# Last feed-forward of a four-layer block: segments by bitwise and on the offset input, GpSimd left out, outputs stored per batch

## The chip, the cores and the metric

One core of one Trainium2 chip runs the whole program. The metric is the device time of one execution in microseconds; three executions of the kernel before are given. A profile of one execution, with a trace of each engine's instructions, stands beside them.

## The reference, cut to what matters

The block is attention, mixture-of-experts feed-forward, a second attention and a last feed-forward, each with a layernorm ahead and a residual behind, on x of 16 batches, 112 tokens and 256 features. The change lies in the last feed-forward alone:

```python
def pwlin_gelu_basic(x, mantissa_bits_in, mantissa_bits_out):
    xq = float2fix(x, mantissa_bits_in)           # round to multiples of 1/256
    y = jnp.interp(xq, _PWL_X, _PWL_Y)            # 33 points of exact GELU on [-4, 4]
    y = jnp.where(xq > 4.0, xq, jnp.where(xq < -4.0, jnp.float32(0.0), y))
    return float2fix(y, mantissa_bits_out)
h = jnp.einsum('bsd,df->bsf', x, w1) + b1          # 256 -> 1024
h = float2fix(h, MANT_BITS)
h = pwlin_gelu_basic(h, MANT_BITS, MANT_BITS)
h = float2fix(h, MANT_BITS)
out = jnp.einsum('bsf,fd->bsd', h, w2) + b2        # 1024 -> 256
return float2fix(out, MANT_BITS)
```

## The kernel before, in words

The program is written by hand: each engine has its own in-order list of instructions, and semaphores join them. The last feed-forward is `ffn1`. Its 1792 tokens are cut into 4 chunks of 448 (4 batches of 112), its 1024 hidden features into 8 groups of 128, so there are 32 tiles of 128x448, numbered n. For each tile TensorE forms the hidden values in PSUM (`up`, 6 matmuls: products of fp16 high and low halves), ScalarE and VectorE apply the rounding and the piecewise-linear GELU, and the result is split into high and low halves for the second product (`down`, 12 matmuls in each of TensorE's turns, two turns for one batch).

The piecewise GELU of a tile goes through: `hidden` (ScalarE: bias and scale), `rounded` (VectorE: rounded to 1/256 by adding 1.5*2^23/256, and clipped below), `clipped` (VectorE: clipped above, offset taken off), `segment` (VectorE: the segment's left end), `distance` (VectorE), two `Gelu` activations at the segment's two ends (ScalarE, `ends`), `over` (ScalarE: what lies beyond 4), `rise` (GpSimd: right minus left), `part` (VectorE: distance times rise), `line` (GpSimd: plus left), `total` (VectorE: rounds and adds `over`), `hi` (ScalarE) and `lo` (VectorE). That makes 7 VectorE, 5 ScalarE and 2 GpSimd instructions of 128x448 for each tile.

The order of work is a software pipeline, a loop over steps n in each engine's list: VectorE's step n works on tile n and finishes tiles n-2, n-3 and n-5. The tiles in between are held in 4 (some in 6) buffers. TensorE's turn n does `up` of tile n and `down` number n-LAG, where LAG is FT + LAST + 1 = 8 + 5 + 1 = 14; the first `down` of a chunk waits for `h_lo` of all the chunk's 8 tiles. `up` can run 4 PSUM banks ahead. After two `down` turns a batch's output leaves PSUM through VectorE (`output`: scale and bias, then rounding) and is added to the residual stream `xs` by GpSimd. `finish` then stores all of `xs` (1792 KB) by one transfer in a block of its own.

Of the kernel before, what the change touches and what calls it, by code (L numbers as in the profile page):

```python
# [22 lines left out]
F16 = mybir.dt.float16  # L23
ACT = mybir.ActivationFunctionType
# [48 lines left out]
SEG_ROUND = 1.5 * 2.0 ** 23 * SEG  # L73
TABLE_END = 4.0
# [36 lines left out]
def build(nc, x, ctx, w, out, layers=4):  # L111
    with ExitStack() as stack:
# [21 lines left out]
        if layers >= 4:  # L134
            ffn1(g, "ln3")
# [43 lines left out]
def finish(g):  # L179

    s_out = g.sem("out_stored")
# [1812 lines left out]
def ffn1(g, ln):  # L1994
# [3 lines left out]
    with ExitStack() as here:  # L1998
# [10 lines left out]
        names = ("up", "hidden", "rounded", "clipped", "seg", "left", "right", "frac", "rise", "part", "over", "y",  # L2009
                 "sum", "h_hi", "h_lo", "down", "out", "out_r", "added")  # L2010
        s = {n: g.sem("f_" + n) for n in names}
        BUFS, LONG = 4, 6
        tile = lambda n, bufs: [sbuf(g, here, f"f_{n}{i}", [P, CW]) for i in range(bufs)]
        t_in, t_c, t_seg, t_left, t_right, t_frac = (tile(n, BUFS) for n in ("in", "c", "seg", "left", "right", "frac"))
        t_round, t_over, t_sum = tile("round", BUFS), tile("over", LONG), tile("sum", LONG)
        H_BUFS = 3
        hh = [pair(g, here, f"f_h{u}", [P, FT, CW]) for u in range(H_BUFS)]
        out_n = [sbuf(g, here, f"f_out{i}", [NQ, D]) for i in range(2)]
        UP_BANKS, DOWN_BANKS = 4, 4
        LAST = 5  # L2020
        LAG = FT + LAST + 1

        with g.block() as block:
            @block.tensor
# [41 lines left out]

            @block.scalar
            def _(act):
# [7 lines left out]
                def over(n):  # L2076
                    act.wait_ge(s["rounded"], n + 1)
                    wait(act, s["sum"], n - LONG + 1)

                    nc.scalar.activation(t_over[n % LONG][:, :], t_round[n % BUFS][:, :], ACT.Relu,  # L2080
                                         bias=-(ROUND + TABLE_END)).then_inc(s["over"], 1)

                def ends(n):
                    i = n % BUFS
                    act.wait_ge(s["seg"], n + 1)
                    wait(act, s["y"], n - BUFS + 1)

                    nc.scalar.activation(t_left[i][:, :], t_seg[i][:, :], ACT.Gelu, bias=-SEG_ROUND).then_inc(s["left"], 1)
                    nc.scalar.activation(t_right[i][:, :], t_seg[i][:, :], ACT.Gelu,  # L2089
                                         bias=SEG - SEG_ROUND).then_inc(s["right"], 1)  # L2090

                def hi(n):
                    c, f = tiles[n]
                    act.wait_ge(s["sum"], n + 1)
                    if f == 0:
                        wait(act, s["down"], CB * (c - H_BUFS + 1))
                    nc.scalar.activation(hh[c % H_BUFS][0][:, f, :], t_sum[n % LONG][:, :], ACT.Identity,
                                         bias=-ROUND).then_inc(s["h_hi"], 1)

                split_hi(act)  # L2100
                for n in steps:
                    if in_work(n):
                        hidden(n)
                    if in_work(n - 1):
                        ends(n - 1)
                        over(n - 1)
                    if in_work(n - 4):
                        hi(n - 4)

            @block.gpsimd  # L2110
            def _(pool):
                def rise(n):
                    i = n % BUFS
                    pool.wait_ge(s["right"], n + 1)
                    nc.gpsimd.tensor_tensor(t_right[i][:, :], t_right[i][:, :], t_left[i][:, :],  # L2115
                                            ALU.subtract).then_inc(s["rise"], 1)

                def line(n):
                    i = n % BUFS
                    pool.wait_ge(s["part"], n + 1)  # L2120
                    nc.gpsimd.tensor_tensor(t_frac[i][:, :], t_frac[i][:, :], t_left[i][:, :], ALU.add).then_inc(s["y"], 1)  # L2121

                def output(b):
                    pool.wait_ge(s["out_r"], b + 1)
                    nc.gpsimd.tensor_tensor(xs[:, b, :], out_n[b % 2][:, :], xs[:, b, :], ALU.add).then_inc(s["added"], 1)

                outputs = 0
                for n in steps:
                    if in_work(n - 2):
                        line(n - 2)  # L2130
                    if in_work(n - 1):
                        rise(n - 1)
                    while outputs < min(BATCH, (n - 1 - LAG) // 2):
                        output(outputs)
                        outputs += 1
                while outputs < BATCH:
                    output(outputs)
                    outputs += 1
                pool.wait_ge(s["added"], BATCH)

            @block.vector
            def _(dve):
                v = nc.vector

                def rounded(n):
                    i = n % BUFS
                    dve.wait_ge(s["hidden"], n + 1)
                    wait(dve, s["clipped"], n - BUFS + 1)
                    wait(dve, s["over"], n - BUFS + 1)

                    v.tensor_scalar(t_round[i][:, :], t_in[i][:, :], ROUND, ROUND - TABLE_END, ALU.add,  # L2151
                                    ALU.max).then_inc(s["rounded"], 1)

                def clipped(n):
                    i = n % BUFS
                    dve.wait_ge(s["rounded"], n + 1)
                    wait(dve, s["frac"], n - BUFS + 1)
                    v.tensor_scalar(t_c[i][:, :], t_round[i][:, :], ROUND + TABLE_END, ROUND, ALU.min, ALU.subtract).then_inc(s["clipped"], 1)  # L2158

                def segment(n):  # L2160
                    i = n % BUFS
                    dve.wait_ge(s["clipped"], n + 1)
                    wait(dve, s["right"], n - BUFS + 1)

                    v.tensor_scalar(t_seg[i][:, :], t_c[i][:, :], (SEG - FIX) / 2, SEG_ROUND, ALU.subtract,  # L2165
                                    ALU.add).then_inc(s["seg"], 1)

                def distance(n):
                    i = n % BUFS
                    dve.wait_ge(s["seg"], n + 1)  # L2170
                    wait(dve, s["sum"], n - BUFS + 1)

                    v.scalar_tensor_tensor(t_frac[i][:, :], t_seg[i][:, :], SEG_ROUND, t_c[i][:, :], ALU.subtract,  # L2173
                                           ALU.subtract).then_inc(s["frac"], 1)

                def part(n):
                    i = n % BUFS
                    dve.wait_ge(s["frac"], n + 1)
                    dve.wait_ge(s["rise"], n + 1)
                    v.scalar_tensor_tensor(t_frac[i][:, :], t_frac[i][:, :], -1.0 / SEG, t_right[i][:, :], ALU.mult,  # L2180
                                           ALU.mult).then_inc(s["part"], 1)

                def total(n):
# [83 lines left out]
```

## Time and profile before

| | us |
|---|---|
| median of three executions | 1949.26 |
| lowest and highest | 1947.01, 1954.13 |
| span of the profiled execution, first to last instruction | 1942.6 |
| last feed-forward, from its first `up` matmul to the end of the span | 1742.95 to 1942.6 |

The device time of the profiled execution itself is not among what was recorded; its span is, and the median of the three executions lies 6.7 us above that span, which holds the launch and the end of the program. Busy time counts an engine's instructions where they overlap only once. A timeline row gives the start, the duration and the instruction; since each engine's instructions overlap a little, what one of them costs in a full queue is the distance from its start to the next one's start, called its pitch below.

### The profile page before, as it was taken

To read this page: it belongs to the slowest core of one execution; us is meant where nothing else is said; L and a number is where in the kernel's file an instruction comes from. 1 tells how busy PE (TensorE), PEld (TensorE's weight loads), DVE (VectorE), ACT (ScalarE), POOL (GpSimd) and SP (SyncE) were. 2 spreads that over 40 slices of the span, in tenths; PEclk is the share of its full clock that TensorE was granted. 3 is DMA by queue.
4 is the path that set the end of the run, shared out by engine and by line. 5 is a ranking of instruction groups with operands and counts; after the bars stand their busy time and mean duration, and the time that the engine had idled before them with its cause. 6 is when DMAs were issued, how large, how long until landed. Compare 5 with 4: busy or idle time off the path is not lost. (4 is left out here: it accounts for less than half of the span.)

```text
span 1942.6 us, 38560 instructions
## 1 busy us (share of the span) xinstructions
PE 1483.2 (76%) x12848; PEld 1195.8 (62%) x12849; DVE 1220.5 (63%) x2154; ACT 1007.3 (52%) x2308; POOL 393.2 (20%) x321
## 2 busy tenths in 40 slices
PE   4788876896348688888805999999999999964455
PEld 4467744775337667777703777777777777741344
DVE  5768755785656422222246777777777777659985
ACT  3566535664147444444404666666666666635441
POOL 1434324352261000000062000000000000005664
PEclk9878876876559889999956999999999999966777
DMA  4000010000355310011025223232223322210001
GB/s 138 17 10 25 17 64 17 22 21 9 120 174 174 107 42 32 30 32 32 30 82 148 57 51 64 62 73 50 50 59 65 72 51 42 42 46 1 1 1 38
DMA packets 111473, 105.03 MB, mean 54 GB/s; under 512 B 40277, under 2 KB 99794, under 8 KB 110754
## 3 DMA queue, kind: packets, MB, share of 16 engines
q1 hardware_dynamic: 108290, 96.36, 18.8%
q0 software_dynamic: 3072, 7.34, 1.2%
q8 instruction: 51, 0.84, 0.2%
q14 instruction: 60, 0.49, 0.1%
HBM read 50.74 MB, written 14.68 MB: 34 GB/s over the span
## 5 line engine op out<-in xcount | busy, mean ns | idle before, releaser
L739 DVE TENSOR_TENSOR a0h_pp_lo<-a0h_p,a0h_pp_hi 125x896 f16<-125x896 f32 x96 | 160.4, 1688 | 64.8 <-ACT a0h_pp_hi L825 64.5
L1764 PE MATMUL psum<-ident,a_p 112*125 112x112 f32 x768 | 143.5, 296 | 36.7 <-DVE a_pT_lo L1920 31.6
L1867 ACT ACTIVATE a_pT_hi<-psum 125x336 f16<-125x336 f32 x256 | 115.2, 450 | 107.6 <-PE psum L1764 106.7
L1494 DVE TENSOR_TENSOR m_h_lo<-m_xn,m_h_hi 128x512 f16<-128x512 f32 x70 | 48.5, 692 | 184.3 <-ACT m_h_hi L1432 184.3
L1920 DVE TENSOR_TENSOR a_pT_lo<-psum,a_pT_hi 125x336 f16<-125x336 f32 x256 | 129.6, 506 | 49.1 <-ACT a_pT_hi L1867 47.8
L1425 ACT ACTIVATE m_xn<-psum,m_b 128x128 f32<-128x128 f32 x280 | 79.8, 368 | 150.9 <-PE psum L1360 148.1
L1859 ACT ACTIVATE a_p<-psum,a_max 112x375 f32<-112x375 f32 x256 | 145.2, 567 | 5.9 <-issue 5.6
L1676 POOL TENSOR_TENSOR a_base<-xs,a_bo 112x256 f32<-112x256 f32 x16 | 13.6, 851 | 602.9 <-DVE xs L1947 602.9
L1779 PE MATMUL psum<-a_v_hi,a_pT_lo 125*112 125x64 f16 x768 | 135.6, 217 | 0.0
L1779 PE MATMUL psum<-a_v_lo,a_pT_hi 125*112 125x64 f16 x768 | 135.0, 216 | 0.0
L1779 PE MATMUL psum<-a_v_hi,a_pT_hi 125*112 125x64 f16 x768 | 131.1, 211 | 3.7 <-DVE a_on L1929 3.5
L821 ACT ACTIVATE a0h_p<-psum 125x896 f32<-125x896 f32 x96 | 87.4, 910 | 86.6 <-PE psum L913 52.4
L1764 PEld LDWEIGHTS psum<-ident,a_p 112*125 112x125 f32 x768 | 104.8, 189 | 42.3 <-issue 35.8
L1915 DVE TENSOR_REDUCE a_max<-psum 112x2 f32<-112x750 f32 x128 | 118.7, 928 | 0.0
L1779 PEld LDWEIGHTS psum<-a_v_hi,a_pT_hi 125*112 125x112 f16 x768 | 101.4, 132 | 25.9 <-DVE a_on L1929 7.0
L1297 POOL DMA_INDIRECT m_xn<-m_outs,m_pos x32 | 29.9, 934 | 393.5 <-DMA m_outs<-m_out 384.0
L927 PEld LDWEIGHTS psum<-a0h_vb,a0h_pp_hi 125*112 125x112 f16 x768 | 104.4, 158 | 7.9 <-issue 4.5
L927 PE MATMUL psum<-a0h_vb,a0h_pp_hi 125*112 125x33 f16 x768 | 105.8, 218 | 4.4 <-DVE a0h_on L750 4.4
L1779 PEld LDWEIGHTS psum<-a_v_lo,a_pT_hi 125*112 125x112 f16 x768 | 102.1, 133 | 10.6
L927 PE MATMUL psum<-a0h_vb,a0h_pp_lo 125*112 125x17 f16 x768 | 106.8, 212 | 0.0
L927 PEld LDWEIGHTS psum<-a0h_vb,a0h_pp_lo 125*112 125x112 f16 x768 | 102.5, 159 | 3.6 <-issue 1.4
L1360 PE MATMUL psum<-m_xbT_hi,m_w_hi 128*128 128x128 f16 x560 | 92.0, 228 | 15.8 <-issue 8.2
(310 smaller groups left out, 4992.5 us busy)
## 6 DMA issues: line engine op xcount, KB each, us to landing
a_kd<-a_kT_hi SPq DMA_DIRECT2D x128, 187.5 KB, 4.1
m_raw<-m_w_in SPq DMA_DIRECT2D x36, 512.0 KB, 4.0
a0h_vb<-a_v SPq DMA_DIRECT2D x16, 386.7 KB
a0kv_ctx<-ctx_in SPq DMA_DIRECT2D x16, 375.0 KB, 7.4
a_ctx<-ctx_in SPq DMA_DIRECT2D x16, 375.0 KB, 4.0
m_rows<-zeros SPq DMA_DIRECT2D x1, 4480.0 KB, 18.2
m_xn<-m_rows SPq DMA_DIRECT2D x35, 128.0 KB, 2.0
m_outs<-m_out SPq DMA_DIRECT2D x35, 128.0 KB, 1.7
```

Source lines behind the costliest of these rows:

```text
L739: v.tensor_tensor(unit_parts(pp[u], 1, k), pf[k % 2][:, :].rearrange("p (h q) -> p h q", q=NQ), unit_parts(pp[u], 0, k), ALU.subtract).the ...
L821: nc.scalar.activation(pf[k % 2][:, :].rearrange("p (i c) -> p i c", i=2), psum[0:KW, 2 * (k % 2):2 * (k % 2) + 2, 0:UC], ACT.Exp, scale=H ...
L927: last = nc.tensor.matmul(ps_o[:, h // HALF_H, h % HALF_H, 0:cols], p[:, t, h, :], vb[u][:, t, h * VC:h * VC + cols], start=n == 0, stop=n ...
L1360: last = nc.tensor.matmul(psum[:, 2 * u + half, (f % HALF_F) * P:(f % HALF_F + 1) * P], w1_part(wt, e, k, f), xbT[u][x][:, k, :], start=i ...
L1425: last = nc.scalar.activation(br[half][:, f * P:(f + 1) * P], psum[:, 2 * u + half, f * P:(f + 1) * P], ACT.Relu, bias=m.b1[:, e, half * H ...
L1494: v.tensor_tensor(hh[u][1][:, fs, 0:P], br[half].rearrange("p (f t) -> p f t", t=P), hh[u][0][:, fs, 0:P], ALU.subtract).then_inc(s["b_lo" ...
L1764: last = nc.tensor.transpose(ps_pt[:, t * NQ:(t + 1) * NQ], pf[h % P_BUFS][:, t * KW:(t + 1) * KW], g.ident[0:NQ, 0:NQ])
L1779: last = nc.tensor.matmul(ps_o[:, h % HALF_H, :], p[:, t * NQ:(t + 1) * NQ], v[:, t, h * HD1:(h + 1) * HD1], start=i == 0, stop=i == 3 * K ...
L1859: nc.scalar.activation(pf[h % P_BUFS][:, :], psum[0:NQ, h % 4, 0:NK], ACT.Exp, bias=neg_max[h // 2 % 4][:, h % 2:h % 2 + 1], accum_out=sum ...
L1867: nc.scalar.activation(pT[h % 2][0][:, :], ps_pt, ACT.Copy).then_inc(s["p_hi"], 1)
L1915: v.tensor_reduce(neg_max[h // 2 % 4][:, :], psum[0:NQ, first:first + 2, 0:NK], AX.X, ALU.max, negate=True).then_inc(s["max"], 1)
L1920: v.tensor_tensor(pT[h % 2][1][:, :], ps_pt, pT[h % 2][0][:, :], ALU.subtract).then_inc(s["p_lo"], 1)
```

## The change

The tile's arithmetic is rewritten. The input is rounded as before by adding the offset ROUND = 1.5*2^23/256, but nothing is clipped, and the offset is left on. In that form the low 6 bits of the pattern are the distance inside a segment of 64 steps, and the rest is the segment's left end, so two bitwise ands on the int32 view give both. The activations take the offset off by their bias. `rise` and `line` are done by VectorE. The rounding of the result is done by a ScalarE instruction (`sum`), and `over` is gone, so a tile has 7 VectorE, 5 ScalarE and no GpSimd instructions. The software pipeline is shorter: LAST is 3 (it was 5), so LAG is 12. A batch's output is one VectorE instruction out of PSUM, one on ScalarE (`out_r`, adds ROUND) and one on VectorE (`added`, takes ROUND off and adds `xs`), the last of them one batch later. SyncE stores each batch (112 KB) as soon as it is added; `finish` only waits for the 16 stores.

```diff
-            sp.dma_start(g.out, g.xs[:, :, :]).then_inc(s_out, 16)
-            sp.wait_ge(s_out, 16)
+            sp.wait_ge(g.s_out, 16 * BATCH)
...
-        LAST = 5
+        LAST = 3
         LAG = FT + LAST + 1
...
+            @block.sync
+            def _(sp):
+                for b in range(BATCH):
+                    sp.wait_ge(s["added"], b + 1)
+                    sp.dma_start(g.out[:, b, :], xs[:, b, :]).then_inc(g.s_out, 16)
...
+            def outputs_by(n):
+                return max(0, min(BATCH, (n - LAG) // 2))
...
                 def ends(n):
+                    act.wait_ge(s["left"], n + 1)
                     wait(act, s["y"], n - BUFS + 1)
+                    nc.scalar.activation(t_left[i][:, :], t_seg[i][:, :], ACT.Gelu, bias=-ROUND)
                     nc.scalar.activation(t_right[i][:, :], t_seg[i][:, :], ACT.Gelu,
+                                         bias=SEG - ROUND).then_inc(s["ends"], 1)
                 def hi(n):
+                    act.wait_ge(s["y"], n + 1)
+                    wait(act, s["h_lo"], n - BUFS + 1)
+                    nc.scalar.activation(t_sum[i][:, :], t_y[i][:, :], ACT.Identity, bias=ROUND).then_inc(s["sum"], 1)
                     act.wait_ge(s["sum"], n + 1)
...
+                def output(b):
+                    act.wait_ge(s["out"], b + 1)
+                    wait(act, s["added"], b - 1)
+                    nc.scalar.activation(out_r[b % 2][:, :], out_n[b % 2][:, :], ACT.Identity,
+                                         bias=ROUND).then_inc(s["out_r"], 1)
+                hidden(0)
                 for n in steps:
                     if in_work(n):
+                        ends(n)
+                    if in_work(n + 1):
+                        hidden(n + 1)
                     if in_work(n - 1):
+                        hi(n - 1)
+                    for b in range(outputs_by(n - 1), outputs_by(n)):
+                        output(b)
...
+                def segment(n):
                     i = n % BUFS
                     dve.wait_ge(s["hidden"], n + 1)
+                    v.tensor_scalar(t_r[i][:, :], t_in[i][:, :], ROUND, None, ALU.add).then_inc(s["rounded"], 1)
+                    dve.wait_ge(s["rounded"], n + 1)
+                    wait(dve, s["ends"], n - BUFS + 1)
+                    r = t_r[i][:, :].bitcast(I32)
+                    v.tensor_scalar(t_seg[i][:, :].bitcast(I32), r, -SEG_STEPS, None, ALU.bitwise_and).then_inc(s["left"], 1)
+                    wait(dve, s["part"], n - BUFS + 1)
+                    v.tensor_scalar(t_dist[i][:, :], r, SEG_STEPS - 1, None, ALU.bitwise_and).then_inc(s["part_of"], 1)
+                def rise(n):
+                    dve.wait_ge(s["ends"], n + 1)
+                    v.tensor_tensor(t_right[i][:, :], t_right[i][:, :], t_left[i][:, :], ALU.subtract).then_inc(s["rise"], 1)
                 def part(n):
                     dve.wait_ge(s["rise"], n + 1)
+                    dve.wait_ge(s["part_of"], n + 1)
+                    v.scalar_tensor_tensor(t_right[i][:, :], t_dist[i][:, :], 1.0 / SEG_STEPS, t_right[i][:, :],
+                                           ALU.mult, ALU.mult).then_inc(s["part"], 1)
+                def line(n):
+                    dve.wait_ge(s["part"], n + 1)
+                    wait(dve, s["sum"], n - BUFS + 1)
+                    v.tensor_tensor(t_y[i][:, :], t_right[i][:, :], t_left[i][:, :], ALU.add).then_inc(s["y"], 1)
...
+                def added(b):
+                    dve.wait_ge(s["out_r"], b + 1)
+                    v.scalar_tensor_tensor(xs[:, b, :], out_r[b % 2][:, :], ROUND, xs[:, b, :], ALU.subtract,
+                                           ALU.add).then_inc(s["added"], 1)
...
                 for n in steps:
                     if in_work(n):
                         segment(n)
+                    if in_work(n - 1):
+                        rise(n - 1)
+                    if in_work(n - 3):
+                        lo(n - 3)
+                    if in_work(n - 1):
+                        part(n - 1)
+                        line(n - 1)
+                    for b in range(outputs_by(n - 1), outputs_by(n)):
+                        output(b)
+                        if b > 0:
+                            added(b - 1)
+                for b in range(outputs_by(steps[-1]), BATCH):
+                    output(b)
+                    if b > 0:
+                        added(b - 1)
+                added(BATCH - 1)
```

## Rows read from the trace of the kernel before

**Rows 1.** The page of the kernel before, its first line.

```profile
span 1942.6 us, 38560 instructions
```

**Rows 2.** Busy us (instructions) of PE, PEld, DVE, ACT, POOL; PEclk; DMA; by stretch.

```profile
1743.00:1823.00 80.00, 46.91 (x214) 25.16 (x215) 76.91 (x109) 41.34 (x81) 41.13 (x31) 0.67 0.00 1
1823.00:1919.00 96.00, 39.82 (x268) 31.12 (x265) 78.21 (x138) 40.26 (x81) 66.44 (x43) 0.73 0.00 1
```

**Rows 3.** Groups of instructions by line, last feed-forward.

```profile
L2121 POOL TENSOR_TENSOR f_frac<-f_frac,f_left 128x448 f32<-128x448 f32 x32 | 56.6, 1769 | 59.0 <-DVE f_frac L2180 59.0
L2115 POOL TENSOR_TENSOR f_right<-f_right,f_left 128x448 f32<-128x448 f32 x32 | 44.6, 1392 | 53.7 <-ACT f_right L2089 53.7
L2188 DVE SCALAR_TENSOR_TENSOR f_sum<-f_frac,f_over 128x448 f32<-128x448 f32 x32 | 39.8, 1244 | 0.0
...
L2165 DVE TENSOR_SCALAR f_seg<-f_c 128x448 f32<-128x448 f32 x32 | 32.7, 1020 | 0.1
...
L2088 ACT ACTIVATE f_left<-f_seg 128x448 f32<-128x448 f32 x32 | 18.4, 576 | 80.7 <-DVE f_seg L2165 80.7
```

**Rows 4.** Timeline: start, duration, instruction; two stretches of VectorE and GpSimd.

```profile
1780.48 1.55 DVE L2188 SCALAR_TENSOR_TENSOR f_sum<-f_frac,f_over 128x448 f32<-128x448 f32 x1
...
1825.25 3.42 POOL L2121 TENSOR_TENSOR f_frac<-f_frac,f_left 128x448 f32<-128x448 f32 x1 [2.90 <-DVE f_frac L2180]
1825.39 0.62 DVE L2188 SCALAR_TENSOR_TENSOR f_sum<-f_frac,f_over 128x448 f32<-128x448 f32 x1
...
1825.92 0.39 DVE L2165 TENSOR_SCALAR f_seg<-f_c 128x448 f32<-128x448 f32 x1
...
1826.22 0.61 DVE L2194 SCALAR_TENSOR_TENSOR f_h_lo<-f_sum,f_h_hi 128x448 f16<-128x448 f32 x1
```

**Rows 5.** Timeline of the stage's first tile on ScalarE and VectorE.

```profile
1745.41 0.63 ACT L2073 ACTIVATE f_in<-psum,f_b 128x448 f32<-128x448 f32 x1 [3.12 <-PE psum L2033]
...
1746.08 0.39 DVE L2151 TENSOR_SCALAR f_round<-f_in 128x448 f32<-128x448 f32 x1 [0.98 <-ACT f_in L2073]
...
1746.51 0.39 DVE L2158 TENSOR_SCALAR f_c<-f_round 128x448 f32<-128x448 f32 x1
...
1748.31 1.28 ACT L2088 ACT_TABLE_LOAD   x1
...
1749.60 0.58 ACT L2088 ACTIVATE f_left<-f_seg 128x448 f32<-128x448 f32 x1
...
1750.08 0.56 ACT L2089 ACTIVATE f_right<-f_seg 128x448 f32<-128x448 f32 x1
```

**Rows 6.** Two slices of 2.5 us; columns as in the stretches above.

```profile
1827.50:1830.00 2.50, 0.00 (x0) 0.00 (x0) 0.33 (x2) 1.34 (x3) 2.50 (x3) 0.91 0.00 0
...
1892.50:1895.00 2.50, 2.50 (x12) 1.77 (x11) 2.50 (x7) 1.29 (x4) 1.81 (x1) 0.62 0.00 0
```

**Rows 7.** Timeline of TensorE, start of its last run of matmuls.

```profile
1919.28 0.42 PE L2050 MATMUL psum<-f_w_lo,f_h_hi 128*112 128x256 f16 x1
1919.49 0.42 PE L2050 MATMUL psum<-f_w_hi,f_h_lo 128*112 128x256 f16 x1
```

**Rows 8.** Chain that ended last: start, us, what; then the timeline behind it.

```profile
1919.05 13.63 PE psum L2050 x96
...
1932.71 0.42 DVE L2201 SCALAR_TENSOR_TENSOR f_out<-psum,f_b 112x256 f32<-112x256 f32 x1 [1.87 <-PE psum L2050]
...
1933.54 0.72 POOL L2125 TENSOR_TENSOR xs<-f_out,xs 112x256 f32<-112x256 f32 x1 [1.89 <-DVE f_out L2204]
1934.66 0.34 SPq L185 DMA_DIRECT2D out<-xs  x1
```

**Rows 9.** Transfers: issues, KB of each, us from issue to landing.

```profile
m_xn<-m_rows SPq DMA_DIRECT2D x35, 128.0 KB, 2.0
m_outs<-m_out SPq DMA_DIRECT2D x35, 128.0 KB, 1.7
...
out<-xs SPq DMA_DIRECT2D x1, 1792.0 KB, 7.5
```

More of the change, by code:

```diff
@@ L23 @@
 F16 = mybir.dt.float16
+I32 = mybir.dt.int32
 ACT = mybir.ActivationFunctionType
@@ L2008, in ffn1 @@
                      [(raw1[:, :, :], [t[:, :, :] for t in w1]), (raw2[:, :, :], [t[:, :, :] for t in w2])])
-        names = ("up", "hidden", "rounded", "clipped", "seg", "left", "right", "frac", "rise", "part", "over", "y",
-                 "sum", "h_hi", "h_lo", "down", "out", "out_r", "added")
+        names = ("up", "hidden", "rounded", "left", "part_of", "ends", "rise", "part", "y", "sum", "h_hi", "h_lo",
+                 "down", "out", "out_r", "added")
         s = {n: g.sem("f_" + n) for n in names}
[L2012 to L2015, printed above, removed]
+        BUFS = 4
+        tile = lambda n, dt=F32: [sbuf(g, here, f"f_{n}{i}", [P, CW], dt) for i in range(BUFS)]
+        t_in, t_r, t_left, t_right, t_y, t_sum = (tile(n) for n in ("in", "r", "left", "right", "y", "sum"))
+        t_seg, t_dist = tile("seg"), tile("dist", I32)
         H_BUFS = 3
@@ L2018, in ffn1 @@
         out_n = [sbuf(g, here, f"f_out{i}", [NQ, D]) for i in range(2)]
+        out_r = [sbuf(g, here, f"f_out_r{i}", [NQ, D]) for i in range(2)]
         UP_BANKS, DOWN_BANKS = 4, 4
-        LAST = 5
+        LAST = 3
         LAG = FT + LAST + 1
         with g.block() as block:
+            @block.sync
[3 more added lines that the diff above has]
+                    sp.dma_start(g.out[:, b, :], xs[:, b, :]).then_inc(g.s_out, 16)
             @block.tensor
@@ L2100, in _ @@
                 split_hi(act)
+                hidden(0)
                 for n in steps:
                     if in_work(n):
-                        hidden(n)
+                        ends(n)
+                    if in_work(n + 1):
+                        hidden(n + 1)
                     if in_work(n - 1):
[L2105 to L2139, printed above, removed]
@@ L2160, in segment @@
[L2160 to L2174, printed above, removed]
+                    v.tensor_scalar(t_r[i][:, :], t_in[i][:, :], ROUND, None, ALU.add).then_inc(s["rounded"], 1)
@@ L2206, in _ @@
                 split_lo(dve)
-                outputs = 0
                 for n in steps:
                     if in_work(n):
-                        rounded(n)
-                    if in_work(n - 2):
-                        part(n - 2)
-                    if in_work(n):
-                        clipped(n)
-                    if in_work(n - 3):
-                        total(n - 3)
-                    if in_work(n):
-                        segment(n)
-                    if in_work(n - LAST):
-                        lo(n - LAST)
-                    if in_work(n):
-                        distance(n)
-                    while outputs < min(BATCH, (n - LAG) // 2):
-                        output(outputs)
-                        outputs += 1
@@ L2228, in _ @@
-                while outputs < BATCH:
-                    output(outputs)
-                    outputs += 1
+                        segment(n)
+                    if in_work(n - 1):
+                        rise(n - 1)
+                    if in_work(n - 3):
+                        lo(n - 3)
[6 more added lines that the diff above has]
+                            added(b - 1)
@@ L2234 @@
+                for b in range(outputs_by(steps[-1]), BATCH):
+                    output(b)
+                    if b > 0:
+                        added(b - 1)
+                added(BATCH - 1)
 def kernel(**inputs):
```

47 lines of the change are left out of this document (9 added, 38 removed).

## The prediction

> **What bounds the kernel now.** I read the page first, for the span of 1942.6 us [rows 1], then busy time by stretch, to find the engine that fills the last feed-forward. VectorE is busy 76.91 of 80 us in its first part and 78.21 of 96 us in the second, when outputs are also made; ScalarE and TensorE are under 60% in both, and TensorE's granted clock averages 0.67 and 0.73 [rows 2]. So VectorE's queue sets the pace, in the second part together with whoever makes it wait. Third came the groups by line, for what fills the queue. The sum at L2188 takes 1244 ns in the mean and the segment at L2165 1020 ns, while GpSimd's two additions are at 1769 and 1392 ns; ScalarE waits 80.7 us in total for the segment [rows 3]. Fourth, the timeline shows what these instructions cost alone. At 1825.39 the same sum takes 0.62 and the segment 0.39 us, with nothing else different but that GpSimd's addition, already started, is stretched to 3.42 us; at 1780.48 the sum took 1.55 [rows 4]. VectorE and GpSimd thus hinder each other: one of the two is served and the other waits. The segment and its two neighbours need 0.30 us each in a full queue, the two-input forms 0.53 (pitches 1825.39 to 1825.92 to 1826.22) [rows 4].
>
> From the first rounding at 1746.08 [rows 5] to the last run of matmuls at 1919.05 [rows 8], which waits for the last low half, are 172.97 us: 5.41 for each of 32 tiles. Behind it come 13.66 us of matmuls, then 9.89 us from the last output instruction (1932.71) to the end of the span, most of it the transfer of 1792 KB, issued at 1934.66 and landed 7.5 later [rows 1, 8, 9]. That leaves 0.44 us behind the landing.
>
> **The change, part by part.** All of it lies in this stage; ahead of 1746.08 nothing moves. On VectorE a tile has seven instructions before and after, and even the same mix: three with one tensor input, four with two. The gain there can only be the contention and the waits for GpSimd.
>
> *VectorE's step.* In the new order: offset add, then an and that needs its result, 0.43 (1746.08 to 1746.51, two such dependent instructions [rows 5]); that and to the other and, 0.30; to the subtraction, 0.30; subtraction 0.53; low half 0.53; product, on which the next depends, 0.62 + 0.04; last addition 0.53 [rows 4]. Sum 3.28 us. The two ands have no row. Bounds: 0.30, the pitch of the one-input f32 forms, and 0.53, that of a two-input form of the same width, which would hold if an int32 and ran at the slower pace. I take 0.30, since shape, place and number of inputs are those of the rows; 0.53 adds 2 x 32 x 0.23 = 14.7 us. The Trainium skill (DVE: opcode table, instruction layouts, handler registers and perf-mode slots, section Perf-mode slots) says that the engine picks the faster two-port mode of a one-source instruction from its operands, and that it engages at 32-bit width too; by it the ands cost what the add costs. No run here shows it yet.
>
> *Outputs.* With every second step from 14 to 30 (nine times) come one output out of PSUM, 0.42 long [rows 8], and one addition of the same size: with an overlap of 0.08 (0.61 less 0.53 [rows 4]) 0.34 and 0.35, together 0.69.
>
> *Does ScalarE keep up?* Its step is two Gelus, the next tile's `hidden`, sum and high half: 0.48 + 0.48 + 0.53 (0.63 less an overlap of 0.10) + 0.60 (the high half waits for the sum, 0.56 + 0.04) + 0.48 = 2.57, plus at most 0.48 for an output [rows 5]. That is under 3.28. The tightest circle spans two steps: the last addition ends 3.37 into a step (2.75 + 0.62); sum and high half take 1.08 until the next Gelu starts, two Gelus 0.96, `hidden` 0.63 and a handover 0.04 + 0.04: 6.12 against 2 x 3.28 = 6.56. It holds with 0.44 to spare, and an output adds 0.48 at most on ScalarE but 0.69 on VectorE. The added waits stand behind work that is done by then: `lo` of tile n-3 needs a high half made a step earlier, `added` an `out_r` two steps old.
>
> *TensorE.* 12 `down` matmuls at 0.21 each when the clock is at 1.2 GHz [rows 7], 6 `up` matmuls with 448 columns for 256, so 0.37 each: 4.8 us a turn, 2.4 at 2.4 GHz. The first `down` of a chunk needs the low half of step 8c+10, some 2.2 us into it, when `up` of tile 8c+12 is done. At the lower clock `up` of 8c+13 then follows 4.8 later, 7.0 after that step's start; ScalarE wants it at two steps and 2.0 us, 8.6. The clock rises under renewed full work: 0.62 is the mean of a slice that TensorE fills whole, so it rose inside it [rows 6]; from there 2.4 is less than a step. So TensorE hides behind VectorE, with a thin cover at the starts of chunks.
>
> *The start.* `ends(0)` now stands ahead of `hidden(1)`, and the load of ScalarE's table (1.28) ahead of both [rows 5]. The first and is ready at 1746.90; load, two Gelus (0.48 each) and `hidden` (0.63) bring the second tile's rounding to 1749.85. If the load slips ahead of the wait, it is 0.85 earlier. I keep the late value.
>
> *The sum.* Step 1 starts at 1749.85, step 14 at +13 x 3.28 = 1792.5, step 32 at +18 x 3.28 + 9 x 0.69 = 1857.75. There subtraction, low half, product and addition end at +2.34 = 1860.1; sum, high half (0.60 each, with the handovers) and the last low half (0.04 + 0.61) end at 1861.95, and the last run of matmuls starts at 1862.05. Its 13.66 us stay: from step 26 (1836.0) + 2.2 TensorE has eight `down` turns and three `up` left, some 16 us with the first two turns slow, so it idles from 1855 to 1862, and in an idle slice the clock fell before (0.91) [rows 6]. At 1875.7 the last output starts: 0.45 VectorE, 0.45 ScalarE (between VectorE's 0.42 for the size and ScalarE's 0.56 for one of 448 columns), 0.46 VectorE, to 1877.1. The last store is issued in the same block, about 0.05 later, where `finish` took 0.40 (1934.26 to 1934.66 [rows 8]). The other 15 are over by then. It moves 112 KB; the nearest rows are 128 KB landed in 2.0 and 1.7 us [rows 9]; I take 2.0. With 0.44 behind it the span ends at 1879.6: 63 us less, 57 in the loop and 6 in the tail. The Trainium skill (DMA: Bandwidth & Descriptors, section Anatomy of one DMA) fits one transfer as 2.0 us plus its bytes at 436 GB/s, which an estimate by that page makes 2.3 here and 6.2 for the old one, where the row has 7.5; it would move the end by 0.3.
>
> The median before is 1949.26, 6.7 above the profiled span, and I carry that over: 1949.3 - 63 = **1886 us**.
>
> **Rivals.**
> - *The ands run at the slow pace*: +14.7, 1901 us. For it: no row of an integer operation of this size; against: the three one-input rows agree whatever they compute. 0.12.
> - *TensorE becomes the bound*, because its clock keeps falling in the gaps. Then 16 turns of the first two chunks cost 4.8 instead of 3.6, +19 less a margin of about 1: 1904 us. For it: means of 0.67 and 0.73 [rows 2]; against: at 4.8 it never pauses, and under full work the clock rose. 0.08.
> - *The change doesn't do what it says*: the long VectorE durations are their own. Then means less clean values, 0.62 + 0.63 a tile, stay: 32 x 1.25 = +40, 1926 us. Against: the pair of durations of one instruction [rows 4]. 0.03.
> - *Slower*: the shortened pipeline makes each tile go round the two engines alone. The place is ScalarE's list, where tile n-1's sum and high half stand ahead of tile n+1's Gelus. One round is 0.82 + 0.03 + 0.48 + 0.60 + 3 x 0.66 + 2 x 0.60 + 0.61 = 5.72, and an output in series 1.35, ten times: 32 x 5.72 + 13.5 = 197 against 173, less 6 in the tail: 1967 us. It decides from 5.9 us a tile on, (173 + 6 + 9.7) / 32. Against: a step's `segment` doesn't depend on the tile before, and the circle above closes in 6.12 for two steps. 0.03.
>
> **How the numbers follow.** The forecast has 0.70; its own range is 1881 to 1893: down 3.4 if the last matmuls run at the faster clock (half of 96 x 0.21 in place of 13.6), 0.85 by the load and 0.3 by the store; up some 0.2 us a step for unseen handovers. The rest, 0.04, are mixtures above it. The range 1880 to 1906 takes in the ands and TensorE, and leaves out the last two rivals and the far tails. A measurement of this kernel tells about 0.5%, 9.7 us, from no change. Faster 0.95, within it 0.02, slower 0.03.
>
> **What would show it.** Right: a segment step of 3.3 us, 3.6 with outputs; all two-input VectorE instructions of 128x448 at 0.62 and the ands at 0.39; VectorE nearly without gaps between 1750 and 1858; a last store landing about 2 us after its issue. Wrong: ands at 0.62; `f_r` waiting for `f_in`, and that for `up`; the subtraction waiting for the Gelus in every step.

## The result and the profile after

Four executions of the changed kernel took 1869.81 to 1885.07 us, median 1881.88. The kernel before, run beside them, had a median of 1948.49. The ratio is 0.9641, with a 95% interval of 0.9607 to 0.9676, and applied to 1949.26 it gives 1879.3 us. The forecast was 1886 with a range from 1880 to 1906. The direction and the mechanism hold, but the time lies 0.7 us below the range, and 6.7 below the forecast. The interval of the ratio makes it 1872.7 to 1886.1 us, so the 0.7 us alone are within the noise; the stage, measured below, tells more.

From here on a mark such as [rows 2] names the rows of before beside which a view is to be read. The profiled execution of after has this first line of its page [rows 1]:

```profile
span 1867.9 us, 38438 instructions
```

The last feed-forward runs in it from the first tile's `f_in` at 1736.96 to the end of the span. I call this stretch the stage: 130.9 us, where before has 197.2 (1745.41 to 1942.6 [rows 1, 5]). The stage is 66.3 us shorter.

First the busy time by stretch [rows 2]. The columns are window, its length, then busy us and instructions of PE, PEld, DVE, ACT, POOL, then granted clock, DMA share and GB/s.

```profile
1757.00:1777.00 20.00, 11.27 (x38) 5.66 (x37) 19.59 (x44) 15.87 (x31) 0.00 (x0) 0.51 0.00 1
1777.00:1797.00 20.00, 16.83 (x124) 12.85 (x122) 19.62 (x44) 15.54 (x32) 0.00 (x0) 1.00 0.02 7
1817.00:1837.00 20.00, 13.12 (x85) 9.96 (x83) 19.62 (x45) 14.86 (x30) 0.00 (x0) 0.83 0.04 11
```

VectorE is busy 98% of each of these slices, and the clock of TensorE makes no difference to that: 44 VectorE instructions went through both at 0.51 and at 1.00. TensorE hides. The groups by line show what became of the stretched instructions [rows 3]:

```profile
L2160 DVE TENSOR_TENSOR f_y<-f_right,f_left 128x448 f32<-128x448 f32 x32 | 20.0, 625 | 1.1
L2147 DVE TENSOR_TENSOR f_right<-f_right,f_left 128x448 f32<-128x448 f32 x32 | 19.8, 618 | 0.0
L2153 DVE SCALAR_TENSOR_TENSOR f_right<-f_dist,f_right 128x448 f32<-128x448 int32 x32 | 19.8, 618 | 0.1
L2165 DVE SCALAR_TENSOR_TENSOR f_h_lo<-f_sum,f_h_hi 128x448 f16<-128x448 f32 x32 | 19.8, 618 | 0.1
...
L2101 ACT ACTIVATE f_sum<-f_y 128x448 f32<-128x448 f32 x32 | 18.5, 577 | 24.3 <-DVE f_y L2160 24.3
...
L2092 ACT ACTIVATE f_left<-f_seg 128x448 f32<-128x448 f32 x32 | 18.1, 565 | 0.9 <-DVE f_seg L2140 0.9
...
L2140 DVE TENSOR_SCALAR f_seg<-f_r 128x448 int32<-128x448 int32 x32 | 12.6, 394 | 1.1
L2135 DVE TENSOR_SCALAR f_r<-f_in 128x448 f32<-128x448 f32 x32 | 12.3, 386 | 2.7 <-ACT f_in L2084 2.7
L2142 DVE TENSOR_SCALAR f_dist<-f_r 128x448 int32<-128x448 int32 x32 | 12.3, 386 | 0.0
```

All four two-input forms stand at 618 to 625 ns in the mean of 32, where the sum was at 1244. The ands take 394 and 386 ns, as the f32 add beside them. ScalarE waited 80.7 us for the segment [rows 3] and waits 0.9 now; its pause has moved to `f_sum`, 24.3 us, which is slack of an engine that VectorE outlasts.

One step of VectorE's queue, from the timeline (start, duration, instruction) [rows 4]:

```profile
1801.70 0.62 DVE L2147 TENSOR_TENSOR f_right<-f_right,f_left 128x448 f32<-128x448 f32 x1
1802.23 0.61 DVE L2165 SCALAR_TENSOR_TENSOR f_h_lo<-f_sum,f_h_hi 128x448 f16<-128x448 f32 x1
1802.77 0.62 DVE L2153 SCALAR_TENSOR_TENSOR f_right<-f_dist,f_right 128x448 f32<-128x448 int32 x1
1803.42 0.62 DVE L2160 TENSOR_TENSOR f_y<-f_right,f_left 128x448 f32<-128x448 f32 x1
1803.96 0.39 DVE L2135 TENSOR_SCALAR f_r<-f_in 128x448 f32<-128x448 f32 x1
1804.38 0.40 DVE L2140 TENSOR_SCALAR f_seg<-f_r 128x448 int32<-128x448 int32 x1
1804.69 0.39 DVE L2142 TENSOR_SCALAR f_dist<-f_r 128x448 int32<-128x448 int32 x1
1804.99 0.62 DVE L2147 TENSOR_TENSOR f_right<-f_right,f_left 128x448 f32<-128x448 f32 x1
```

The subtraction comes again after 3.29 us. The gaps between starts are 0.53, 0.54, 0.65, 0.54, 0.42, 0.31 and 0.30, the forecast's terms nearly one by one.

The stage's start [rows 5], by the same view:

```profile
1736.96 0.63 ACT L2084 ACTIVATE f_in<-psum,f_b 128x448 f32<-128x448 f32 x1 [3.12 <-PE psum L2040]
...
1737.61 1.28 ACT L2092 ACT_TABLE_LOAD   x1
...
1738.05 0.39 DVE L2140 TENSOR_SCALAR f_seg<-f_r 128x448 int32<-128x448 int32 x1
...
1740.50 0.39 DVE L2135 TENSOR_SCALAR f_r<-f_in 128x448 f32<-128x448 f32 x1 [1.75 <-ACT f_in L2084]
```

The table load starts at 1737.61, while the and that its Gelu waits for ends only at 1738.44. It ran ahead of the wait, and 0.83 us of it is covered. The chain that ended last (start, us, what) and the transfers [rows 8, 9]:

```profile
1851.84 12.27 PE psum L2057 x96
...
1864.13 0.44 DVE f_out L2171
...
1864.59 0.43 ACT f_out_r L2111
...
1865.04 0.43 DVE xs L2176
```

```profile
out<-xs SPq DMA_DIRECT2D x16, 112.0 KB, 1.9
```

Behind the last matmul are 3.8 us, where before had 9.9.

### The profile page after: what moved, and what is told of

The parts are those of the page before. It is cut to its first block and busy times, and to the rows that moved or that the text cites. A ratio compares the mean times of both kernels' runs of the same rounds, so it can differ in the third digit from the quotient of the medians.

```text
span 1867.9 us, 38438 instructions
## 1 busy us (share of the span) xinstructions
PE 1469.2 (79%) x12848; PEld 1186.3 (64%) x12849; DVE 1178.1 (63%) x2154; ACT 1017.9 (54%) x2324; POOL 281.0 (15%) x241
## 5 line engine op out<-in xcount | busy, mean ns | idle before, releaser
L1777 PEld LDWEIGHTS psum<-a_v_hi,a_pT_lo 125*112 125x112 f16 x768 | 102.2, 133 | 0.0
```

The costliest lines, as they stand in the source:

```text
L1777: last = nc.tensor.matmul(ps_o[:, h % HALF_H, :], p[:, t * NQ:(t + 1) * NQ], v[:, t, h * HD1:(h + 1) * HD1], start=i == 0, stop=i == 3 * K ...
```

## The experiments

In each the stage is measured as above, from the first `f_in` to the end of the span, in one profiled execution. Why the stage and not the total comes out of the first two runs.

### The two kernels once more

**The kernel before, unchanged.**

> The kernel before, unchanged. Theory: all that the two profiled executions differ in ahead of the last feed-forward (its first matmul at 1742.95 before, at 1734.50 after) is variation between executions, since the instructions there are the same; the ratio to the kernel before is 1.000 within 0.35%, the start of the stage lies anywhere between 1732 and 1752, and the stage itself, from its first matmul to the end of the span, takes 199.6 us within 1.5. Rival: the start is fixed by the kernel, so it comes at 1743 within 1 again, and the change moves something ahead of its own stage.

Ratio 0.9997 (0.9970 to 1.0024); stage 197.2 us, as in the first profile.

**The kernel after, unchanged.**

> The changed kernel, unchanged. Theory: the stage takes 133.4 us within 2 (66 less than before), whatever its start; the ratio comes between 0.962 and 0.969, that is -66 us (0.966) give or take the variation ahead of the stage. Rival: the change also saves some 8 us ahead of its stage; then the start comes at 1734 within 1 and the ratio at 0.962.

Ratio 0.9628 (0.9590 to 0.9665), median 1877.28; stage 131.0 us. The stage repeats within 0.1 us in both kernels; what lies ahead of it doesn't. It begins at 1745.4 and 1750.4 in before, at 1737.0 and 1754.2 in after, with the same instructions, so a start that the kernel fixes, the rival of both runs, is out. Between the first two profiles most of the difference is made in the first attention: VectorE starts its last output instruction there (`a0h_on`) at 474.1 us in before and at 460.7 in after, 13.4 us apart; the second attention gives some of this back. Between the two profiles of before it is the second attention that makes the difference, with 638 us in one and 645 in the other, from its first `a_pT_lo` to its last. This is busy time between 300 and 530 us, columns as above, first in before, then in after:

```profile
300.00:530.00 230.00, 167.53 (x1304) 135.85 (x1304) 154.27 (x252) 113.58 (x158) 87.74 (x52) 0.68 0.12 39
```

```profile
300.00:530.00 230.00, 153.22 (x1306) 124.05 (x1306) 164.70 (x300) 112.96 (x156) 87.74 (x52) 0.72 0.12 38
```

With as many matmuls, the execution with the mean clock of 0.72 has got further by 530 (300 VectorE instructions for 252). Over 55 executions the kernel before runs from 1938.95 to 1961.60 us, with a mean of 1949.9 and a standard deviation of 5.5; over 10 the kernel after has a mean of 1879.4 and a deviation of 6.7. I took the stage, 1.9 us (about what an execution's time has above its span) and the mean of the executions together: ahead of the stage lie 1750.6 us in before and the variant with its arithmetic (59 executions, standard error 0.7), 1749.5 in after and its variants (42, error 1.1). So nothing that can be told from zero was saved or lost there. The ten executions of after by themselves give 1746.6, 4.2 less than before's 1750.8, with an error of 2.2, so a small saving there is neither shown nor excluded. What the runs show of the change is its 66.3 us in the stage. From here on the stage decides, since it resolves tenths.

### Is it GpSimd that stretches VectorE's instructions?

**After, with two useless additions on GpSimd for each tile.**

```diff
+            @block.gpsimd
+            def _(pool):
...
+                for n in range(len(tiles)):
+                    pool.wait_ge(s["left"], n + 1)
+                    for u in range(2):
+                        nc.gpsimd.tensor_tensor(t_idle[2][:, :], t_idle[0][:, :], t_idle[1][:, :],
+                                                ALU.add).then_inc(s_idle, 1)
+                        pool.wait_ge(s_idle, 3 + 2 * n + u + 1)
```

> The changed kernel, and beside it GpSimd does two additions of 128x448 for each tile on tiles of its own that nobody reads or waits for. VectorE's list is untouched. Theory (the two engines hinder each other): VectorE's step grows from 3.29 by 1.2 to 1.7 us, the two-input forms or the one-input forms show durations well over 0.62 and 0.39, and the stage takes 170 to 185 us in place of 133. Rival (VectorE's long durations before were its own instructions' or their waits): the durations stay at 0.62 and 0.39 and the stage at 133 to 135.

Ratio 0.9954 (0.9921 to 0.9987): additions that nobody waits for give back most of the gain. The stage is 189.1 us, 58.2 more. Counted from the first matmul, as the expectation counts, it is 191.5: on the side of the contention and above the range given for it. The groups by line of this run:

```profile
L2138 POOL TENSOR_TENSOR f_idle<-f_idle 128x448 f32<-128x448 f32 x64 | 81.0, 1266 | 91.7 <-DVE f_seg L2154 89.2
L2161 DVE TENSOR_TENSOR f_right<-f_right,f_left 128x448 f32<-128x448 f32 x32 | 48.9, 1528 | 0.0
L2179 DVE SCALAR_TENSOR_TENSOR f_h_lo<-f_sum,f_h_hi 128x448 f16<-128x448 f32 x32 | 46.7, 1459 | 0.0
...
L2167 DVE SCALAR_TENSOR_TENSOR f_right<-f_dist,f_right 128x448 f32<-128x448 int32 x32 | 21.2, 663 | 0.1
L2174 DVE TENSOR_TENSOR f_y<-f_right,f_left 128x448 f32<-128x448 f32 x32 | 20.0, 625 | 1.1
```

And its timeline, where one sees which instructions overlap:

```profile
1799.18 2.61 POOL L2138 TENSOR_TENSOR f_idle<-f_idle 128x448 f32<-128x448 f32 x2 [2.56 <-DVE f_seg L2154]
1799.26 1.56 DVE L2161 TENSOR_TENSOR f_right<-f_right,f_left 128x448 f32<-128x448 f32 x1
1800.74 1.54 DVE L2179 SCALAR_TENSOR_TENSOR f_h_lo<-f_sum,f_h_hi 128x448 f16<-128x448 f32 x1
1802.20 0.61 DVE L2167 SCALAR_TENSOR_TENSOR f_right<-f_dist,f_right 128x448 f32<-128x448 int32 x1
```

The two GpSimd additions lie over the subtraction and the low half, and just these two go from 0.62 to 1.5. The product that starts at 1802.20, when they are over, takes 0.61. Each of the 64 additions costs VectorE 58.2 / 64 = 0.91 us. Two additions a tile is what the kernel before had. The Trainium skill (GPSIMD Engine Reference, section 1. Specifications) says that GpSimd shares its SBUF interfaces with VectorE and contends with instructions that have two SBUF inputs or run in a two-port mode; for the two-input ones this trace agrees, with 1528 for 618 ns.

**Before, with GpSimd's three additions moved to VectorE.** That makes nine VectorE instructions for a tile and none on GpSimd; the arithmetic stays that of before.

```diff
-            @block.gpsimd
-            def _(pool):
...
+                    if in_work(n - 2):
+                        line(n - 2)
                     if in_work(n - 3):
                         total(n - 3)
...
                     if in_work(n):
                         distance(n)
+                    if in_work(n - 1):
+                        rise(n - 1)
```

> The kernel before with GpSimd's three additions done by VectorE and nothing else changed: 9 instead of 7 VectorE instructions a tile. Theory (contention): all fall to their clean pitches, a step costs 3 x 0.30 + 6 x 0.53 = 4.08 and an output 1.1 more, the loop takes about 148 us instead of 173, the stage about 174, ratio 0.987. Rival (no contention): two instructions of 0.53 more a tile, stage 233, ratio 1.017.

Ratio 0.9852 (0.9808 to 0.9896), stage 169.9 us: 27.3 less than before, with *more* work on the engine that sets the pace. Counted from the first matmul it is 172.4, where the contention theory had about 174 and its rival 233. The sum of before, for comparison with [rows 3]:

```profile
L2157 DVE SCALAR_TENSOR_TENSOR f_sum<-f_frac,f_over 128x448 f32<-128x448 f32 x32 | 19.6, 612 | 0.0
L2163 DVE TENSOR_TENSOR f_right<-f_right,f_left 128x448 f32<-128x448 f32 x32 | 19.6, 611 | 0.4 <-ACT f_right L2089 0.4
```

The step is 4.12 us (its roundings start at 1787.12, 1791.23, 1795.36). So of the 66.3 us, 27.3 come by taking GpSimd out alone. The other 39.0 are the new arithmetic and the stores: two VectorE instructions fewer for a tile (4.12 - 3.29 = 0.83 us, 26.6 us in 32 tiles), 6.1 by the stores (below), about 4.0 by the outputs (1.11 us in this run's queue, 0.67 in after's, taken nine times), 1.2 by the last run of matmuls (13.43 us here), and some 1.1 that I didn't trace. The split holds for this order of the two steps; with the new arithmetic, two additions a tile on GpSimd cost 58.2 us (above).

**After, with the subtraction alone on GpSimd.**

```diff
-                    if in_work(n - 1):
-                        rise(n - 1)
...
+            @block.gpsimd
+            def _(pool):
+                for n in range(len(tiles)):
+                    i = n % BUFS
+                    pool.wait_ge(s["ends"], n + 1)
+                    nc.gpsimd.tensor_tensor(t_right[i][:, :], t_right[i][:, :], t_left[i][:, :],
+                                            ALU.subtract).then_inc(s["rise"], 1)
```

> The changed kernel with one of its VectorE subtractions a tile (right minus left) done by GpSimd, as before. Theory (contention outweighs the instruction taken away): VectorE loses 0.53 us a step and pays 0.6 to 0.95 for the one instruction that GpSimd's addition blocks, so the stage takes 134 to 145 us from its first f_in, slower than 131.0. Rival (the work moved is what counts): 17 us less, 114.

Ratio 0.9682 (0.9641 to 0.9724), stage 139.7 us, 8.8 more than after, as the contention theory had it. One VectorE instruction less for each tile makes the stage longer. Its groups:

```profile
L2133 POOL TENSOR_TENSOR f_right<-f_right,f_left 128x448 f32<-128x448 f32 x32 | 43.2, 1351 | 123.2 <-ACT f_right L2093 123.2
...
L2163 DVE TENSOR_TENSOR f_y<-f_right,f_left 128x448 f32<-128x448 f32 x32 | 32.2, 1005 | 1.1
...
L2143 DVE TENSOR_SCALAR f_r<-f_in 128x448 f32<-128x448 f32 x32 | 19.4, 606 | 3.0 <-ACT f_in L2084 2.7
...
L2179 DVE SCALAR_TENSOR_TENSOR xs<-f_out_r,xs 112x256 f32<-112x256 f32 x16 | 11.5, 721 | 0.1
```

The instructions that lie beside GpSimd's are now the last addition (1005 for 625 ns), the next tile's rounding (606 for 386) and the outputs' addition to `xs` (721 for 415): a one-input form is stretched as well, as the segment at L2165 was in before [rows 3]. Over 32 tiles and 16 outputs that is 12.2 + 7.0 + 4.9 = 24.1 us against 17.0 saved (32 x 0.53), 7.1 lost. Another 1.4 are the last run of matmuls, 13.63 us for 12.27; together 8.5 of the 8.8. Two steps without output take 7.27 us for 6.59 (from 1764.84 to 1772.11), two with one 7.62 for 7.26 (from 1816.09 to 1823.71).

### The parts beside the arithmetic

**After, with one store of 1792 KB at the end.**

```diff
-                for b in range(BATCH):
-                    sp.wait_ge(s["added"], b + 1)
-                    sp.dma_start(g.out[:, b, :], xs[:, b, :]).then_inc(g.s_out, 16)
...
+            sp.dma_start(g.out, g.xs[:, :, :]).then_inc(g.s_out, 16)
```

> The changed kernel, but xs is stored by one transfer at the end, in a block of its own, as before. Theory: the 16 transfers of 112 KB lie behind VectorE's work and only the last one counts, so undoing this costs the block's 0.4 us and the longer landing, 7.5 in place of some 2: from the last matmul's output to the end of the span 9.8 us in place of 3.8, the stage 137.0 us from its first f_in in place of 131.0 (+6.0), nothing else moved. Rival: the small stores delay VectorE or ScalarE, or are paid by the queue; then part of the 6 us is given back in the loop.

Ratio 0.9688 (0.9648 to 0.9728), stage 137.1 us: the stores per batch are worth 6.1 us, and the other 15 don't hinder the loop. Landing takes 7.5 us again, as in [rows 9], for 1.9.

**After, with LAST = 5 as before.** The edit is that number.

> The changed kernel with LAST = 5 in place of 3, so that the second product and the outputs come two turns later, as before. Theory (the depth is not where the gain comes from): VectorE's steps stay at 3.29 and 3.6 us; the stage moves by less than 3 us from 131.0, upwards if at all, by outputs left for the end. Rival: the shorter pipeline is worth 5 us or more.

Ratio 0.9665 (0.9613 to 0.9717), stage 130.4, 0.5 us shorter than with 3. The shortened pipeline neither made the gain nor cost anything that matters, so the serial round of the fourth rival isn't near. In after the subtraction, which would wait for the Gelus in such a round, has 0.0 us of idle time before it (the group at L2147 above).

**After, with the last chunk's second product made tile by tile.** TensorE makes the 12 matmuls of each finished tile at once, in PSUM banks of the then idle first product.

```diff
+                def down_last(k):
+                    c = CHUNKS - 1
+                    if k == 0:
+                        pe.wait_ge(s["hidden"], CHUNKS * FT)
+                    pe.wait_ge(s["h_lo"], c * FT + k + 1)
+                    for j in range(CB):
+                        for i, (h, wt) in enumerate(products(hh[c % H_BUFS], w2)):
+                            last = nc.tensor.matmul(psum[0:NQ, j, 0:D], h[:, k, j * NQ:(j + 1) * NQ], wt[:, k, :],
+                                                    start=k == 0 and i == 0, stop=k == FT - 1 and i == 2)
...
```

> The changed kernel, where the last chunk's second product runs tile by tile as its eight hidden tiles become ready, into the four PSUM banks that `up` no longer needs, and outputs 9 to 11 are made while VectorE waits for the last high half. Same arithmetic. Theory: what follows the last low half falls from 16.1 us (12.3 of matmuls, 3.8 behind them) to one tile's 1.3 to 2.6 us of matmuls and four outputs 0.7 apart with 3.8 behind the last, together 7 to 9; the stage takes 122.5 to 125 us from its first f_in, 6 to 8.5 less than 131.0. Rival: the outputs of chunk 2 or the switch of banks hold the matmuls back, and less than 3 us are won.

Stage 123.8 us, 7.1 less than after, inside what was expected. The chain that ended last has for the run of 12.27 us:

```profile
1862.08 1.86 PE psum L2069 x15
```

The ratio, 0.9649 (0.9613 to 0.9685), doesn't show the 7.1 us: the executions of a kernel spread over more than that. It is the shortest stage with the full computation; as a device time it can't be told from after here.

### What would bound it next

**After, without the low half of the hidden value**, then the same with the last chunk tile by tile.

```diff
-                    if in_work(n - 3):
-                        lo(n - 3)
...
-                        for i, (h, wt) in enumerate(products(hh[c % H_BUFS], w2)):
+                        for i, (h, wt) in enumerate(products(hh[c % H_BUFS], w2)[:2]):
```

> The kernel after without the low half of the hidden value: VectorE's instruction for it and the 8 matmuls of 24 that use it in each batch's pair of turns are left out, so the output lacks what that half adds; the first turn of a chunk waits for the high half instead. It asks what bounds the loop next. VectorE alone: a step of 3.29 less 0.53 = 2.76 us. The circle over two steps (last addition, sum, high half, two Gelus, next hidden) shrinks by the same instruction: 6.12 - 0.53 = 5.59, 2.80 a step, so the two are nearly even. Stage of 130.9 us then falls by 31 x 0.5 = 15 to 16 in the loop, 0.65 by the last low half and 4.1 in the last run of matmuls (64 for 96): about 110 (107 to 114). Rival: TensorE becomes the bound. Its turn is 6 x 0.37 + 8 x 0.21 = 3.9 us at 1.2 GHz, over the 2.8 of a step, and 1.95 at 2.4; if its clock is low in half of its 24 turns with both products, the stage is 117 to 125, and ScalarE's hidden waits for it.

> The same without the low half (left out as in the run before), and the second product of the last chunk made tile by tile as the tiles are finished. If the last run of matmuls is only an end effect, what is left behind the last high half is 8 matmuls for 64, 5 us less than the run before: about 105 (102 to 109). If TensorE is the bound in the loop, it has the same work and gains less than 2 us.

Stage 115.7 us (ratio 0.9567, 0.9513 to 0.9620), 15.2 less than after where I had expected 17 to 24, and 108.9 (ratio 0.9581, 0.9537 to 0.9625), 6.8 less again and at the upper edge of what was expected. A step of the first, in VectorE's timeline:

```profile
1774.69 0.62 DVE L2147 TENSOR_TENSOR f_right<-f_right,f_left 128x448 f32<-128x448 f32 x1
1775.35 0.63 DVE L2153 SCALAR_TENSOR_TENSOR f_right<-f_dist,f_right 128x448 f32<-128x448 int32 x1
1776.01 0.62 DVE L2160 TENSOR_TENSOR f_y<-f_right,f_left 128x448 f32<-128x448 f32 x1
...
1777.58 0.62 DVE L2147 TENSOR_TENSOR f_right<-f_right,f_left 128x448 f32<-128x448 f32 x1
```

The step is 2.89 us, not 2.80. The low half stood between the subtraction and the product that needs it; without it the product starts 0.66 behind the subtraction, not 0.53, so that an instruction of 0.53 saves 0.40. The stage lies between what the two theories gave, and the timeline decides: VectorE's own queue still sets the pace. TensorE's turn of 3.9 us at the lower clock would be longer than this step, and yet it didn't hold the loop up: from 1756 to 1849 us the chain that ended last has nothing but VectorE's instructions. ScalarE is close behind VectorE in this run, busy 18.1 of 20 us between 1780 and 1800. In after, TensorE's turn has 12 matmuls of the second product instead of 8, so this run doesn't settle the second rival (TensorE becomes the bound) there; after's own trace does, as the account below shows. The last run has 64 matmuls in 9.99 us; I had expected 8.2.

## Why the prediction was right and where it failed

**What bounds the kernel, and the contention: right, and shown.** Idle additions on GpSimd bring the long durations back in after, and taking them out of before ends them there. The third rival (the long durations are their own) is refuted by both.

**The ands: right.** 394 and 386 ns; the rival with 0.12 needed 0.62. They sit at the time of the f32 add, 386 ns, as the prediction took from the Trainium skill (DVE: opcode table, instruction layouts, handler registers and perf-mode slots, section Perf-mode slots), and the trace agrees.

**The step: right.** 3.28 us forecast, 3.296 measured (from 1749.57 to 1782.53 in ten). Outputs add 0.67 every second step (7.26 us for two, from 1800.00 to 1807.26) where I had 0.69.

**ScalarE and TensorE keep up: right.** Behind the first tile VectorE waited once for `f_in`, 1.75 us at the second tile, and never again. ScalarE's `f_in` never waited for TensorE behind the first tile, while TensorE's matmuls of the first product waited 6.6 us, in six places, for `f_in` to free their banks. At a granted clock of 1.00 its turn took 2.44 us (1779.16 to 1781.60) in a step of 3.29. The chain of the work that ended last, as the profile infers it, does run through TensorE from 1771.67 to 1792.70, up to an output at 1792.74. But that output, batch 1, needs only TensorE's first four turns of the second product, done by 1782.9, and VectorE has no pause ahead of it, so that part of the chain is no wait.

**The stores: right.** 2.0 us taken, 1.9 measured; 3.77 from the last output instruction to the end of the span, 3.9 forecast. The fit that the prediction cites from the Trainium skill (DMA: Bandwidth & Descriptors, section Anatomy of one DMA) is measured there on transfers that GpSimd issues, while SyncE issues these; for 112 KB it gives an estimate of 2.3 us, where the trace has 1.9. The sum didn't use it.

**The sum: three terms mis-sized, all to the same side.** Forecast for the stage: 1745.41 to 1879.6, 134.2 us; measured 130.9. The missing 3.3 us:

| step of the prediction | forecast | measured |
|---|---|---|
| first `f_in` to the second tile's rounding | 4.44 | 3.54 |
| from there to step 32's subtraction | 107.9 | 107.0 |
| from there to the last run of matmuls | 4.30 | 4.33 |
| the last run of matmuls | 13.66 | 12.27 |
| behind it | 3.9 | 3.77 |

In the first I had both values and kept the wrong one: "If the load slips ahead of the wait, it is 0.85 earlier. I keep the late value." It slipped.

In the second I priced every step alike. Steps 1 and 2 have no low half to make (2.89 us each, 0.8 saved together), the first output has no `added` behind it (0.33 in place of 0.69), and the other eight outputs save 0.02 each; the 0.016 us more in each of the other 29 steps, some 0.5, give a part back.

The third is "Its 13.66 us stay". The reason given was that TensorE idles ahead of the run and the clock falls. It did fall, and yet the run was shorter. Slices of 2.5 us around the run in after, columns as above:

```profile
1845.00:1847.50 2.50, 0.00 (x0) 0.00 (x0) 2.47 (x6) 1.11 (x3) 0.00 (x0) 1.00 0.16 46
1847.50:1850.00 2.50, 0.00 (x0) 0.00 (x0) 2.47 (x6) 1.26 (x3) 0.00 (x0) 0.66 0.01 3
1850.00:1852.50 2.50, 0.66 (x4) 0.69 (x5) 2.45 (x7) 1.75 (x4) 0.00 (x0) 0.50 0.16 46
1852.50:1855.00 2.50, 2.50 (x13) 2.50 (x12) 0.56 (x2) 0.44 (x2) 0.00 (x0) 0.50 0.31 92
1855.00:1857.50 2.50, 2.50 (x25) 2.50 (x24) 0.76 (x2) 0.42 (x1) 0.00 (x0) 0.98 0.00 0
```

And in before:

```profile
1912.50:1915.00 2.50, 0.00 (x0) 0.00 (x0) 2.50 (x4) 0.58 (x1) 1.69 (x2) 0.50 0.00 0
...
1922.50:1925.00 2.50, 2.50 (x13) 2.50 (x12) 0.54 (x2) 0.00 (x0) 0.00 (x0) 0.50 0.00 0
1925.00:1927.50 2.50, 2.50 (x25) 2.50 (x24) 0.21 (x2) 0.00 (x0) 0.72 (x1) 0.98 0.00 0
```

In before the run starts at 1919.05 and the clock rises about 1925, 6 us later; in after it starts at 1851.84 and the rise comes about 1855, 3 us later. A shorter part of the run is at 1.2 GHz. The same run took 12.28, 12.22, 12.25 and 12.24 us in the repeat, with one store, with depth 5 and with the idle additions; it took 13.62 in the repeat of before, 13.43 in before without GpSimd, and 13.63 with the subtraction on GpSimd. So it belongs to the kernel's timing and not to one execution. What decides between the two lengths I haven't found.

**The range: too narrow at the bottom.** It was made from the terms of the sum alone. Its own low values (3.4 for the run, 0.85 for the load) were there, but I let 1880 stand as the edge, and the way executions differ wasn't in it at all. "6.7 us above that span, and I carry that over" took a chance distance for a constant: an execution's time is about 1.9 us above its own span (1869.81 beside 1867.9). So the profiled execution of before, whose time isn't on record, was most likely one that ran ahead of the median by the other 4.8. That did the forecast itself no harm, since the sum takes only the difference of 63 us off the median; it hid how far executions lie apart. With 66.3 us less in the stage and the kernel's mean of 1949.9 the expectation is 1883.6; the four executions came out below it (ratio times 1949.26 is 1879.3), which a standard deviation of 5 to 7 over four allows. All ten of after, with their mean of 1879.4, still lie 4.2 below it, twice their error of 2.1, so a small gain ahead of the stage stays possible. Of the 6.7 us that separate forecast and result, 3.3 are the terms above, and 3.4 are not explained by anything in the stage and are of the size of the executions' spread; their cause stays open. With the three terms at their measured sizes the sum gives 1883.0, inside the range; what carries the result out of it is this remainder, for which a range made from the terms alone had no room.

## What to carry to other kernels

Where two engines hinder each other, as VectorE and GpSimd do here, an instruction moved to the idle one isn't free. Look for one instruction with two durations in the timeline and for what lies beside it; moving the work back onto the "full" engine can then shorten the queue, here by 27 us with two instructions more a tile. Price the first and last steps of a pipeline apart, since parts of their work are missing. Take the spread between executions into a range before its terms, and judge small edits by a stretch that repeats, not by the total.

## What the runs showed that I had not expected

- GpSimd's addition of 128x448 (1.27 us in the mean of 64) holds one VectorE instruction back by about 0.9 us, a two-input one in the runs with idle additions; with the subtraction moved, a one-input form went from 386 to 606 ns in the mean.
- The load of ScalarE's table ran ahead of the semaphore wait of the instruction that it serves: start 1737.61, while the awaited and ended at 1738.44.
- With the same instructions ahead of it, the last stage begins anywhere from 1737.0 to 1759.2 us in the profiled executions of these kernels, while the stage itself repeats within 0.1 us in the two kernels that were profiled twice.
- An execution's device time is 1.7 to 2.1 us above its span, 1.9 as a rule.
